# Conv and lin products in three fp32r parts, int16 counts added on their own, plain one-hots on GpSimd

## The edit

- Conv and lin are each three fp32r products. ScalarE writes h a second time, rounded to fp32r (`hT_hi`), and rounds the two weights; GpSimd subtracts to get the low parts.
- The counts are kept in int16 from the start: VectorE's add of a chunk is split in two, one for the weights (fp32) and one for the counts (int16). The copies of the counts to int16 are gone, and fewer blocks have to be zeroed at the start (15 for 20).
- In the first pass over the edges GpSimd makes the plain one-hot in place of VectorE. GpSimd makes the weighted copy with the rest for even chunks, ScalarE for odd ones; before, GpSimd did all.
- The sum of the counts over the tiles for the degrees moves from GpSimd to VectorE, among the maxima of rhs.

```diff
-ZEROS_AT = {0: (7, 8), 2: (8, 9), 3: (9, 17), 4: (17, 18), 5: (18, 19), 6: (19, 20)}
+ZEROS_AT = {0: (7, 8), 2: (8, 9), 3: (9, 12), 4: (12, 13), 5: (13, 14), 6: (14, 15)}
+ZEROS = 15
+CONV_HI_AT = {12: 0, 14: 1, 16: 2, 18: 3}
+CONV_LO_AT = {16: 0, 18: 1, 20: 2, 22: 3}
...
+CONV_STARTS_AT = min(c for c in range(CH) if issued(c) >= ENC * KD)
+LIN_HI_AT = {CONV_STARTS_AT + 14 + 2 * k: k for k in range(MB)}
...
-        edges = tiles(0, 2 * NT, PADN)
-        counts = edges[:, NT:2 * NT, :]
+        edges = tiles(0, NT, PADN)
...
-        counts16 = at(NT * PADN, NT * N // 2).bitcast(I16).rearrange("p (s n) -> p s n", n=N)
-        x_staged = tiles(NT * PADN + NT * N // 2, STAGED, D)
-        assert NT * PADN + NT * N // 2 + STAGED * D <= o_a
-        g_lo = own("g_lo", NT * PADN + NT * N // 2, [128, NT, H])
-        w1 = tiles(NT * PADN + NT * N // 2 + GROUND * H, KD, H, 128)
+        counts16 = at(NT * PADN, NT * PADN // 2).bitcast(I16).rearrange("p (s n) -> p s n", n=PADN)
...
+            def plain_hot(c, b):
+                pool.tensor_scalar(lo_hot[b][0:TN, 2, 0:TN], iota[0:TN, 0:TN], src_lo[:, bass.ds(c, 1)], None,
+                                   ALU.is_equal).then_inc(plain_ready, 1)
+            def low_h(n):
+                c0, cn = COLS[n // MB]
+                pool.wait_ge(h_hi_set, n + 1)
+                pool.wait_ge(mm_out, n + 1)
+                part = hT_raw[:, n % MB, c0:c0 + cn]
+                pool.tensor_tensor(hT_lo[0:TN, n % MB, c0:c0 + cn], part,
+                                   hT_hi[0:TN, n % MB, c0:c0 + cn].bitcast(F32), ALU.subtract).then_inc(h_lo_set, 1)
+            def low_conv(k):
+                pool.wait_ge(conv_hi_set, k + 1)
+                pool.tensor_tensor(convw_lo[0:TN, k, :], convw[:, k, :], convw_hi[k][0:TN, :].bitcast(F32),
+                                   ALU.subtract).then_inc(conv_lo_set, 1)
+            def low_lin(k):
+                pool.wait_ge(lin_hi_set, k + 1)
+                pool.tensor_tensor(linw_lo[0:TN, k, :], linw[:, k, :], linw_hi[0:TN, k, :].bitcast(F32),
+                                   ALU.subtract).then_inc(lin_lo_set, 1)
             pool.wait_ge(npass_set, 1)
-            npass = pool.value_load(npass_i[0:1, 0:1], min_val=1, max_val=NWIN)
-            with pool.Fori(0, npass) as j:
-                with pool.Fori(0, CH - SLOTS + 1, SLOTS) as c:
-                    for b in range(SLOTS):
-                        pool.wait_ge(plain_ready, j * CH + c + b + 1)
-                        pool.tensor_tensor(lo_hot[b][0:TN, 1, 0:TN], lo_hot[b][0:TN, 2, 0:TN].bitcast(F32),
-                                           w_rest[:, bass.ds(c + b, 1)].to_broadcast([TN, TN]),
-                                           ALU.mult).then_inc(rest_ready, 1)
+            n = 0
+            for c in range(CH):
+                if c >= SLOTS:
+                    pool.wait_ge(chunk_sum, c - SLOTS + 1)
+                plain_hot(c, c % SLOTS)
+                if c % 2 == 0:
+                    pool.wait_ge(plain_ready, c + 1)
+                    pool.tensor_tensor(lo_hot[c % SLOTS][0:TN, 1, 0:TN], lo_hot[c % SLOTS][0:TN, 2, 0:TN].bitcast(F32),
+                                       w_rest[:, c:c + 1].to_broadcast([TN, TN]), ALU.mult).then_inc(even_rest, 1)
+                if c in CONV_LO_AT:
+                    low_conv(CONV_LO_AT[c])
+                if n < ENC and group_end(n) <= issued(c - 4):
+                    low_h(n)
+                    n += 1
+                if c - 4 in LIN_HI_AT:
+                    low_lin(LIN_HI_AT[c - 4])
             pool.wait_ge(edges_done, 1)
-            pool.tensor_tensor(deg_sum_rows, counts[:, 0, 0:N], counts[:, 1, 0:N], ALU.add).then_inc(deg_rows, 1)
-            for s in range(2, NT):
-                pool.wait_ge(deg_rows, s - 1)
-                pool.tensor_tensor(deg_sum_rows, deg_sum_rows, counts[:, s, 0:N], ALU.add).then_inc(deg_rows, 1)
             pool.wait_ge(rmax, KD)
-            pool.wait_ge(counts_set, 2)
+            pool.wait_ge(deg_sum, 1)
...
                 dve.wait_ge(chunk_sum, i + 1)
                 if not first:
+                    dve.wait_ge(weight_added, i)
+                window = edges[:, :, bass.ds(start, W)]
+                dve.tensor_tensor(window, bank(4 + b, NT * W).rearrange("p (a w) -> p a w", w=W),
+                                  window, ALU.add).then_inc(weight_added, 1)
+                if not first:
                     dve.wait_ge(chunk_added, i)
-                window = edges[:, :, bass.ds(start, W)]
-                dve.tensor_tensor(window, bank(4 + b, 2 * NT * W).rearrange("p (a w) -> p a w", w=W),
+                window = counts16[:, :, bass.ds(start, W)]
+                dve.tensor_tensor(window, bank(4 + b, NT * W, TN, NT * W).rearrange("p (a w) -> p a w", w=W),
                                   window, ALU.add).then_inc(chunk_added, 1)
...
+                if k == 0:
+                    dve.tensor_tensor(deg_sum_rows, counts16[:, 0, 0:N], counts16[:, 1, 0:N],
+                                      ALU.add).then_inc(deg_rows, 1)
+                else:
+                    dve.wait_ge(deg_rows, k)
+                    dve.tensor_tensor(deg_sum_rows, deg_sum_rows, counts16[:, k + 1, 0:N],
+                                      ALU.add).then_inc(deg_rows, 1)
                 if k % 3 == 1:
                     hout(k // 3)
+            dve.wait_ge(deg_rows, NT - 2)
+            dve.tensor_tensor(deg_sum_rows, deg_sum_rows, counts16[:, NT - 1, 0:N], ALU.add).then_inc(deg_rows, 1)
             hout(3)
             dve.wait_ge(deg_sum, 1)
             dve.tensor_scalar(deg_c[0:TN, :], bank(4, NT), 1.0, None, ALU.max).then_inc(deg_col, 1)
             dve.reciprocal(dis_c[0:TN, :], deg_c[0:TN, :]).then_inc(dis_set, 1)
             dve.wait_ge(dis_set, 1)
-            dve.tensor_copy(first_counts, counts[:, 0, 0:N]).then_inc(counts_set, 1)
-            dve.wait_ge(counts_set, 1)
-            dve.tensor_copy(counts16[:, 0, :], first_counts).then_inc(counts_set, 1)
-            for t in range(1, NT):
-                dve.wait_ge(counts_set, t + 1)
-                dve.tensor_copy(counts16[:, t, :], counts[:, t, 0:N]).then_inc(counts_set, 1)
-                if t % 3 == 0:
-                    hout(3 + t // 3)
+            for a in range(4, 7):
+                hout(a)
...
+            def weigh_rest(c, b):
+                act.activation(lo_hot[b][0:TN, 1, 0:TN], lo_hot[b][0:TN, 2, 0:TN].bitcast(F32), ACT.Copy,
+                               scale=w_rest[:, bass.ds(c, 1)]).then_inc(rest_ready, 1)
             def group_out(n):
                 act.wait_ge(mm, n + 1)
                 if n < ENC:
                     c0, cn = COLS[n // MB]
                     m = n % MB
-                    act.activation(hT[:, m, c0:c0 + cn], bank(n % 4, cn), ACT.Sigmoid,
+                    act.activation(hT_hi[0:TN, m, c0:c0 + cn], bank(n % 4, cn), ACT.Sigmoid,
+                                   bias=benc_c[0:TN, m:m + 1]).then_inc(h_hi_set, 1)
+                    act.activation(hT_raw[:, m, c0:c0 + cn], bank(n % 4, cn), ACT.Sigmoid,
                                    bias=benc_c[0:TN, m:m + 1]).then_inc(mm_out, 1)
...
+                if c % 2:
+                    weigh_rest(c, c % SLOTS)
+                if c in CONV_HI_AT:
+                    k = CONV_HI_AT[c]
+                    act.wait_ge(ld_conv, LANDED)
+                    act.activation(convw_hi[k][0:TN, :], convw[:, k, :], ACT.Copy).then_inc(conv_hi_set, 1)
+                if c in LIN_HI_AT:
+                    k = LIN_HI_AT[c]
+                    act.wait_ge(ld_lin, LANDED)
+                    act.activation(linw_hi[0:TN, k, :], linw[:, k, :], ACT.Copy).then_inc(lin_hi_set, 1)
...
-            def chunk_product(b, i):
+            def chunk_product(b, i, first=False):
                 pe.wait_ge(high_ready, i + 1)
-                pe.wait_ge(rest_ready, i + 1)
+                if first:
+                    pe.wait_ge(rest_ready if i % 2 else even_rest, i // 2 + 1)
+                else:
+                    pe.wait_ge(rest_ready, i - CH // 2 + 1)
...
-                        pe.wait_ge(ld_conv, LANDED)
-                        pe.wait_ge(mm_out, ENC)
-                    elif k == 0:
+                        pe.wait_ge(conv_lo_set, MB)
+                    if k == 0:
                         pe.wait_ge(mm_out, n - 3)
                     if j < CONV:
-                        last = pe.matmul(bank(n % 4, EMB), hT[:, k, j * TN:(j + 1) * TN], convw[:, k, :],
-                                         start=(k == 0), stop=(k == MB - 1))
+                        if k == 0:
+                            pe.wait_ge(h_lo_set, MB * (1 + sum(c0 < (j + 1) * TN for c0, _ in COLS[1:])))
+                        nodes = slice(j * TN, (j + 1) * TN)
+                        high, low = hT_hi[0:TN, k, nodes], hT_lo[0:TN, k, nodes]
+                        w_high_k, w_low_k = convw_hi[k][0:TN, :], convw_lo[0:TN, k, :]
```

(67 more changed lines are left out.)

## The computation

```python
h    = sigmoid(layernorm(x) @ wenc.T + benc)             # 1250 x 500
h2   = h @ conv_weight                                   # "conv"
agg  = segment_sum(h2[src] * edge_weight[:, None], dst)  # edge sum
hout = agg + h @ lin_weight.T                            # "lin"
x    = x + hout @ wdec.T + bdec
# then: an int8-quantised product; a graph layer of 4 steps that needs, for each
# (src, dst), how many edges there are, and each node's degree; a gated FFN
```

## Baseline

| | |
|---|---|
| median of 3 runs | 1124.1 us (1124.05 to 1124.33) |
| profiled execution, own time | 1125.02 us |
| its span | 1123.2 us |
| PE busy | 1095.5 us (98%) |
| DVE busy | 731.4 us (65%) |
| ACT busy | 495.4 us (44%) |
| POOL busy | 426.0 us (38%) |
| chain that ended last | PE 87%, DVE 7%, ACT 3% |
| encoder with edge chunks | about 45 to 120 us |
| conv and lin with edge chunks | about 120 to 213 us |
| edge sum and degrees (lines 1600, 1586) | 215.57 to 303.44 us |

### One profiled run, no edit

How to read it: one execution, slowest core, us unless ns; L and a number is a source line. 1 busy time by engine, 2 the same in 40 slices (tenths; PEclk the granted TensorE clock), 3 DMA queues, 4 the chain that set the end, 5 groups by cost and what they waited for, 6 DMA issues and landing times.

```text
span 1123.2 us, 14910 instructions
## 1 busy us (share of the span) xinstructions
PE 1095.5 (98%) x4996; PEld 816.4 (73%) x4996; DVE 731.4 (65%) x1438; ACT 495.4 (44%) x867; POOL 426.0 (38%) x394
## 2 busy tenths in 40 slices
PE   5999999999998999999999999999999999999998
PEld 3666666655676555577878778777789987789986
DVE  6899999757589978766785876856422366332232
ACT  8744444332078411443543645537543324653310
POOL 2133333564075011244454554564333333333331
PEclk9999999999999999999999999999999999999999
DMA  9200101342143300010000000010122212222226
GB/s 246 55 1 1 36 1 38 78 127 55 51 135 93 103 1 1 19 56 1 1 19 1 1 1 1 1 38 19 57 76 76 75 57 75 75 76 76 75 75 202
DMA packets 32265, 61.09 MB, mean 54 GB/s; under 512 B 2667, under 2 KB 21450, under 8 KB 32195
## 3 DMA queue, kind: packets, MB, share of 16 engines
q1 hardware_dynamic: 32195, 60.18, 18.1%
HBM read 55.06 MB, written 5.12 MB: 54 GB/s over the span
## 4 chain that ended last, share of the span: by engine, by line
PE 87%; DVE 7%; ACT 3%; issue 1%; POOL 1%; DMA 0%; SPq 0%; DVEq 0%; ACTq 0%
PE ps L1738 22%; PE ps L1784 18%; PE ps L1803 10%; PE ps L1600 8%; PE ps L1654 6%; PE ps L1531 6%; PE ps L1515 3%; PE ps L1543 3%; PE ps L1550 3%; PE ps L1645 3%; PE ps L1504 2%; PE ps L1517 2%; PE ps L1631 2%; DVE arena_high L648 1%; DVE st L630 1%
## 5 line engine op out<-in xcount | busy, mean ns | idle before, releaser
L590 POOL TENSOR_TENSOR w_lo<-w_raw,w_hi 128x1024 fp32r<-128x1024 f32 x48 | 115.4, 2405 | 208.6 <-ACT w_hi L1326 206.5
L585 POOL TENSOR_TENSOR m_lo<-m_scratch,m_hi 125x500 fp32r<-125x500 f32 (+1 forms) x120 | 137.7, 1157 | 144.7 <-ACT m_hi L1336 144.6
L1738 PE MATMUL ps<-g_hi,m_hi 125*125 125x512 f32 x400 | 159.8, 400 | 2.2 <-DVE state L965 2.2
L1738 PE MATMUL ps<-g_lo,m_hi 125*125 125x512 f32 x400 | 158.2, 395 | 0.0
L1738 PE MATMUL ps<-g_hi,m_lo 125*125 125x512 f32 x400 | 157.7, 394 | 0.0
L1784 PE MATMUL ps<-w_hi,x_hi 128*125 128x512 f32 x320 | 126.6, 396 | 1.1 <-DVE x_lo L1078 1.1
L1784 PE MATMUL ps<-w_hi,x_lo 128*125 128x512 f32 x320 | 126.1, 394 | 0.0
L1784 PE MATMUL ps<-w_lo,x_hi 128*125 128x512 f32 x320 | 126.0, 394 | 0.0
L1336 ACT ACTIVATE m_hi<-m_scratch 125x500 fp32r<-125x500 f32 (+1 forms) x120 | 66.3, 552 | 122.5 <-PE ps L1738 62.8
L947 DVE TENSOR_TENSOR m_scratch<-ps,arena_low 125x500 f32<-125x500 f32 (+1 forms) x120 | 69.5, 585 | 67.5 <-ACT ps L1361 65.8
L1515 PE MATMUL ps<-win_hot,lo_hot 125*125 125x220 f32 x320 | 112.1, 433 | 0.0
(11 more groups left out here) (182 smaller groups left out, 2209.3 us busy)
## 6 DMA issues: line engine op xcount, KB each, us to landing
w_raw<-in_W_ffn SPq DMA_DIRECT2D x48, 512.0 KB, 3.5
arena_high<-in_x SPq DMA_DIRECT2D x10, 448.0 KB
arena_high<-in_rhs SPq DMA_DIRECT2D x8, 512.0 KB, 3.7
arena_low<-in_rhs SPq DMA_DIRECT2D x8, 512.0 KB, 4.0
arena_low<-in_x SPq DMA_DIRECT2D x7, 448.0 KB
out_x<-arena_low SPq DMA_DIRECT2D x1, 2240.0 KB
arena_low<-in_W SPq DMA_DIRECT2D x1, 2048.0 KB, 9.1
arena_high<-in_wenc_t SPq DMA_DIRECT2D x4, 500.0 KB, 9.0
```

The costliest lines, as they stand in the source:

```text
L585: pool.tensor_tensor(m_lo[0:TN, p % RING, m], m_scratch[0:TN, p % RING, m], m_hi[0:TN, p % RING, m].bitcast(F32), ALU.subtract).then_inc(l ...
L590: pool.tensor_tensor(split_view(w_lo[b][:]), raw_view(w_raw[raw][:]), split_view(w_hi[b][:].bitcast(F32)), ALU.subtract).then_inc(w_lo_set, 1)
L1738: last = pe.matmul(bank(t % ACCS), lhs[0:TN, slot, m], rhs_s[0:TN, s, :], start=(s == 0 and i == 0), stop=(s == NT - 1 and i == 2))
```

## Forecast, written ahead of the run

The prediction took TensorE to bound the stretch where the change acts. Cheaper conv and lin products, 14 to 17 us all on the path, made 1124 less 15, 1109 us, with a range of 1104 to 1121 us.

## On the chip

The edit cost 0.82% of the run time.

The change made the kernel slower: 1133.72 us (1131.84 to 1134.56) against 1124.21 us before (1124.05 to 1124.44), a ratio of 1.0082, 95% interval 1.007 to 1.0094. The profiled executions have spans of 1132.6 us after and 1123.2 us before.

The account below looks back on a forecast made before the run.

Parts of the forecast that it names:

- Three fp32r products save 0.17 to 0.21 us each, 14 to 17 us in all: Conv and lin: three fp32r products take 0.64 to 0.68 us against 0.85 for one fp32 product, worth 80 full ones.
- If a one-hot costs about what a rest does: Chunks of edges: GpSimd, with one-hots, half its 0.39 us rests and subtractions, needs 0.6 to 0.8 us, below the period.
- nothing is gained there: Encoder: its products stay as they are, so no time is saved in that stretch.
- The strongest way to the other side is GpSimd, at 0.9 us for a one-hot: Chunks: GpSimd needs about 1.2 us each, 192 us instead of 168, ending near 1147 us; any slowdown over 0.2%: chance 0.10.
- VectorE's degree sums should fit, with perhaps a microsecond lost: Behind the edges: the sums replace copies and should end within TensorE's first 29.38 us of the edge sum.
- VectorE ends slightly lighter: Chunks: VectorE loses the plain one-hot; each half of the split 0.61 us add costs a little over half.

## Review

### Why the prediction was wrong

The forecast was 1109 us, 15 us gained, in a range of 1104 to 1121; 1133.7 us was measured, 9.5 lost. Two causes, of about 10 us each, stand behind it, and both were shown by undoing them: with the nine adds of the degree sum put in one run the kernel took 1122.4 us, and with the low parts moved from GpSimd to VectorE as well, 1112.0 us, 1.2% under the kernel before. The clock adds an uncertainty to the first: of its 11 us, up to 1.7 can be a slower clock behind the degree product that the kernel before shows too, without any wait.

- **Three fp32r products save 0.17 to 0.21 us each, 14 to 17 us in all.** The mechanism held, the size a little less. In the chain of waits of the kernel after (start us, us, what), three products of lin and the first two matmuls of a chunk look like this:

```profile
196.95 0.69 PE ps L1638 x3
197.64 0.21 PE ps L1594 x2
...
197.97 0.69 PE ps L1638 x3
```

  Three took 0.69 us, 0.23 us each, where the fp32 product took 0.85: 0.16 us saved, times 80 is 12.8 us. Conv and lin went from 95.1 to 86.5 us in the changed kernel and to about 83 us with the low parts off GpSimd, 12 us less than before.

- **If a one-hot costs about what a rest does (the copy weighted with the rest of the weight), GpSimd needs 0.6 to 0.8 us per chunk of edges, below the time that TensorE takes from one chunk to the next.** This step failed, in two terms. A one-hot took 0.63 us on GpSimd where a rest of the same 125 x 125 had taken 0.39; with half a rest (0.22) it comes to 0.85 us a chunk, still under TensorE's 1.03 in the encoder. The subtractions, counted in words and given no number of their own, took 1.07 to 1.28 us each, and they do not come evenly: eight of the twenty stand in 24 us of the encoder. There GpSimd was busy for 23.3 us, and TensorE got 17 chunks through, where it got 23 in as long a stretch with the subtractions on VectorE. At the rest's price for a one-hot those 24 us would just have held 23 chunks (an estimate: 23 one-hots of 0.39 us, half as many rests of 0.41 and 9.4 us of subtractions are 23 us); at 0.6 us, the price there, they come to 28. The encoder, of which the prediction said that nothing is gained there, lost 7.9 us, and with the subtractions on VectorE it came back to 77.0 us. With the subtractions left on GpSimd and only the encoder's rests taken off it, it came back to 79.7 us, so 4.5 us of the loss are shown to be GpSimd's pace; the rest goes with the subtractions, and part of that may be VectorE's one-hots held up beside them, which is not shown. The Trainium skill, "GPSIMD Engine Reference", section "Elementwise — side-by-side cycle accounting", gives about 2.6 cycles an element to an operation with two inputs and 1.8 at best to a tight loop. Read as a price list, that would have made the one-hot, with one tensor input, the cheaper of the two; here the measurement decides the other way, 0.63 against 0.39 us. The prediction had taken the two for about equal.

- **The strongest way to the other side is GpSimd, at 0.9 us for a one-hot.** The engine was right, and the threshold was too high: 0.63 us was enough where the subtractions crowd. (The 1147 us named for that case are 1148 by its own terms, 24 us more than 1124.) The measured 1133.7 us lie on that side, but half of the loss came from the next step.

- **VectorE's degree sums should fit, with perhaps a microsecond lost.** This step failed too, and it is slightly the larger part of the loss. The adds are short, 13 us in all, but in VectorE's order each waits for a maximum of rhs, and the maxima wait for loads. The sum ended at 250 us, TensorE was ready at 242.9, waited 7.1 us, and then ran the degree product at half clock, 4.4 for 2.1 us. On GpSimd, before, the adds took 28 us, but depended on no load, and were over at 243.5 us, when TensorE asked for them at 244.8. With the adds in one run the wait was gone (11 us gained), and with the degrees asked for two groups later, and the adds left where they were, it was gone too (12 us gained, 1121.7 us), although the sum itself ended nearly as late as ever (248 us). The prediction compared the work with the first 29.38 us of TensorE's edge sum and left out what the work stands behind.

- **VectorE ends slightly lighter.** It held: 72.8 us busy of 84.1 in the encoder, for 74.8 of 76.3. How little room that is shows where the plain one-hots are put back on VectorE beside the split add, with the subtractions still on GpSimd: VectorE 86.2 us busy of 87.2, and 1131.5 us.

### What to carry to other kernels

When work moves into another engine's instruction order, ask first what that order waits for: a cheap sum put behind loads comes as late as the loads, and an engine that asks for it at a fixed place pays the whole delay. When an off-path engine gets several small jobs, add all of them up with a measured price for each, and do it where they crowd and not on the average: here work that nearly fitted the stretch as a whole cost TensorE six chunks in 24 us of it. And price an operation on GpSimd by a run of that operation, not by a neighbour of the same size.

### What the runs showed of the hardware

- GpSimd's compare of a tensor with a per-partition scalar, 125 x 125 from bf16, took 0.63 us, and its product of two operands of that size 0.39 us when it ran beside the VectorE of the kernel before.

- VectorE's one-hot is held up while a GpSimd subtraction runs. Timeline of the kernel after (start, length, engine, line, what):

```profile
70.66 1.25 POOL L570 TENSOR_TENSOR convw_lo<-arena_high,convw_hi 125x500 fp32r<-125x500 f32 x1
70.86 1.18 DVE L752 TENSOR_SCALAR win_hot<-iota,arena_high 125x220 fp32r<-125x220 bf16 x1
```

  The subtraction ends at 71.91 us and the one-hot, 0.325 us at the median, at 72.04. VectorE's adds from PSUM were not touched in the same place (0.38 and 0.39 us beside a subtraction at 68.6 us). The maxima of rhs, two inputs in SBUF, took 1.9 to 3.7 us before the change, while GpSimd's adds ran, and 1.23 us as soon as those were over, at 243.5 us (timeline of the kernel before); with GpSimd idle after the change they took 1.22 us.

```profile
218.77 3.67 DVE L812 TENSOR_TENSOR arena_high<-arena_high 128x1024 f32<-128x1024 f32 x1
...
245.90 1.23 DVE L812 TENSOR_TENSOR arena_high<-arena_high 128x1024 f32<-128x1024 f32 x1 [1.36 <-ACT arena_high L1235]
```

  The Trainium skill, "SBUF — State Buffer", section "SBUF: two separate sides", says that VectorE and GpSimd share a port pair that one of them holds for a whole instruction, against VectorE operations in a two-port mode or with two inputs in SBUF. The traces agree for the maxima, which have two such inputs; that the one-hot runs in a two-port mode is not shown here, only that it was held up.

- The granted clock of TensorE was 0.70 over 7.0 us without work and 0.50, 1.2 GHz, in the 4.5 us behind it; over the 28.6 us that followed it was 0.91, and the last eight groups of the edge sum took 57.2 us. Without the wait they took either 54.7 us, at full clock throughout, or 56.4 us. The kernel before is of the second kind: TensorE ran the twenty products with one column each of the degrees at full clock, without idling, and the granted clock was 0.66 in the 4 us behind them. The same 56.4 us, with 0.66 over the next 5 us, came up with the one-hots back on VectorE and with the encoder's rests on ScalarE. What decides between the two is not shown. Busy time of the kernel before behind the degrees (stretch, length, PE, PEld, DVE, ACT and POOL, granted clock, DMA share, GB/s):

```profile
247.00:251.00 4.00, 4.00 (x8) 1.78 (x8) 2.00 (x4) 2.34 (x2) 0.00 (x0) 0.66 0.10 36
```
